# Feed-forward stage: expert rows gathered a group further ahead, mixed rows in two buffers, down products spread over the FF tiles

### What does this kernel compute?

```
h = x + mamba2(rmsnorm(x))                      # 4 x 1024 tokens, 256 wide
h = h + moe(rmsnorm(h))                         # sum of two experts' rows, weighted
x = layernorm(x + h)                            # the stage of the change starts here
gate = silu((x @ w_gate) * s_gate)              # 256 -> 1024, weights int8
up   = (x @ w_up) * s_up
y    = ((gate * up) @ w_down) * s_down          # 1024 -> 256
out  = layernorm(x + y)
```

### What was edited?

- POOL: `gather(2)` now stands ahead of the loop, and round g gathers group g + 3. The two buffers of `back` stay.
- `mixed` has two buffers, so `mix_first(g)` waits for x1 of group g - 2.
- DVE: the steps between the tiles have other places, and the second half of a group's down product is scaled, added and normalized one group later than the first half (tile 5 of the next group, then tiles 1 to 6 of the one after).
- PE: one eighth of the down product behind each of tiles 1 to 6, two behind tile 7.
- ACT: `scale2` stands at tile 7 instead of tile 3.

```diff
-        mixed = sb("mixed", [P, CH, D])
+        mixed = sb("mixed", [P, 2, CH, D])
...
             gather(0)
             gather(1)
             deviation(0, norm, "var_ready", "x1_ready", "rs_ready")
+            gather(2)
             for g in range(NG + 2):
...
-                if g + 2 < NG:
-                    gather(g + 2)
+                if g + 3 < NG:
+                    gather(g + 3)
...
-                if f == 3 and g >= 2:
+                if f == 7 and g >= 2:
                     scale2(g - 2)
...
                     unit(g, f)
-                    if g and 1 <= f <= KF // 2:
-                        down(g - 1, 2 * f - 2)
-                        down(g - 1, 2 * f - 1)
+                    if g and f:
+                        down(g - 1, f - 1)
+                    if g and f == KF - 1:
+                        down(g - 1, f)
...
-                if g:
-                    dve.wait_ge(s["x1_ready"], g)
+                if g >= 2:
+                    dve.wait_ge(s["x1_ready"], g - 1)
...
-                if f == 0:
-                    if g >= 2:
-                        y_moments(g - 2)
+                if f == 0 and g + 1 < NG:
+                    stats(g + 1, 0, mixed[:, (g + 1) % 2], "mixed_both", "mix_stats")
+                if f == 1:
                     if g + 1 < NG:
                         mix_moments(g + 1)
+                    if g >= 2:
+                        scale_down(g - 2, 1)
                 if f == 2:
                     if g + 1 < NG:
                         mix_shift(g + 1)
                     if g >= 2:
-                        y_shift(g - 2)
-                if f == 3 and 1 <= g <= NG:
-                    scale_down(g - 1, 0)
-                if f == 4 and g + 2 < NG:
-                    mix_first(g + 2)
+                        add_x1(g - 2)
+                if f == 3 and g >= 2:
+                    stats(g - 2, 1, y[:, g % 2], "y_ready", "y_stats")
+                if f == 4 and g >= 2:
+                    y_moments(g - 2)
                 if f == 5:
                     if 1 <= g <= NG:
-                        scale_down(g - 1, 1)
+                        scale_down(g - 1, 0)
                     if g + 2 < NG:
-                        mix_second(g + 2)
-                if f == 6 and 1 <= g <= NG:
-                    add_x1(g - 1)
-                if f == 7 and 1 <= g <= NG:
-                    stats(g - 1, 1, y[:, (g - 1) % 2], "y_ready", "y_stats")
-                if f == 6 and g + 1 < NG:
-                    x_parts(g + 1)
+                        mix_first(g + 2)
+                if f == 6:
+                    if g + 1 < NG:
+                        x_parts(g + 1)
+                    if g >= 2:
+                        y_shift(g - 2)
                 if f == 7 and g + 2 < NG:
-                    stats(g + 2, 0, mixed, "mixed_both", "mix_stats")
+                    mix_second(g + 2)
...
-            stats(1, 0, mixed, "mixed_both", "mix_stats")
```

More of the change, by code:

```diff
@@ L1575, in scale1 @@
                     act.wait_ge(s["y_ready"], g - X1_BUFS + 1)
-                normalize(x1[:, g % X1_BUFS], mixed, norm, "x1_ready")
+                normalize(x1[:, g % X1_BUFS], mixed[:, g % 2], norm, "x1_ready")
             def scale2(g):
@@ L1676, in mix_first @@
                 dve.wait_ge(s[f"res_in{g % 2}"], 16 * (g // 2 + 1))
-                if g:
-                    dve.wait_ge(s["x1_ready"], g)
+                if g >= 2:
+                    dve.wait_ge(s["x1_ready"], g - 1)
                 for c in range(CH):
-                    i = stt(mixed[:, c], back[:, g % 2, c, 0], share[:, 0, CH * g + c:CH * g + c + 1],
+                    i = stt(mixed[:, g % 2, c], back[:, g % 2, c, 0], share[:, 0, CH * g + c:CH * g + c + 1],
                             res[:, g % 2, c], ALU.mult, ALU.add)
@@ L1686, in mix_second @@
                 for c in range(CH):
-                    i = stt(mixed[:, c], back[:, g % 2, c, 1], share[:, 1, CH * g + c:CH * g + c + 1],
-                            mixed[:, c], ALU.mult, ALU.add)
+                    i = stt(mixed[:, g % 2, c], back[:, g % 2, c, 1], share[:, 1, CH * g + c:CH * g + c + 1],
+                            mixed[:, g % 2, c], ALU.mult, ALU.add)
                 i.then_inc(s["mixed_both"], 1)
@@ L1763, in between @@
                     if g >= 2:
-                        y_shift(g - 2)
-                if f == 3 and 1 <= g <= NG:
-                    scale_down(g - 1, 0)
-                if f == 4 and g + 2 < NG:
-                    mix_first(g + 2)
+                        add_x1(g - 2)
[3 more added lines that the diff above has]
+                    y_moments(g - 2)
                 if f == 5:
                     if 1 <= g <= NG:
-                        scale_down(g - 1, 1)
+                        scale_down(g - 1, 0)
                     if g + 2 < NG:
-                        mix_second(g + 2)
-                if f == 6 and 1 <= g <= NG:
-                    add_x1(g - 1)
-                if f == 7 and 1 <= g <= NG:
-                    stats(g - 1, 1, y[:, (g - 1) % 2], "y_ready", "y_stats")
-                if f == 6 and g + 1 < NG:
-                    x_parts(g + 1)
+                        mix_first(g + 2)
[4 more added lines that the diff above has]
+                        y_shift(g - 2)
                 if f == 7 and g + 2 < NG:
-                    stats(g + 2, 0, mixed, "mixed_both", "mix_stats")
+                    mix_second(g + 2)
             mix_first(0)
             mix_second(0)
-            stats(0, 0, mixed, "mixed_both", "mix_stats")
+            stats(0, 0, mixed[:, 0], "mixed_both", "mix_stats")
             mix_moments(0)
```

### Where does the old version spend its time?

How to read it: one execution, slowest core, us unless ns; L and a number is a source line. 1 busy time by engine, 2 the same in 40 slices (tenths; PEclk the granted TensorE clock), 3 DMA queues, 4 the chain that set the end, 5 groups by cost and what they waited for, 6 DMA issues and landing times. The chain is left out here.

```text
span 1286.4 us, 21831 instructions
## 1 busy us (share of the span) xinstructions
PE 1135.1 (88%) x7496; PEld 1001.3 (78%) x7497; DVE 687.0 (53%) x1645; ACT 620.7 (48%) x1279; POOL 369.0 (29%) x328
## 2 busy tenths in 40 slices
PE   0799999899989998899999999999999268888896
PEld 0576768686767686799999999999999247777785
DVE  3576667676767665765322332332332256777654
ACT  1664656555555543354554454454454144444453
POOL 1203133333434243464321304044000432333300
PEclk9899999999999989889999999999999678889898
DMA  2020101010202011263313133121211321121101
GB/s 104 5 70 1 38 1 66 5 67 5 70 1 70 12 43 66 82 219 134 106 41 114 41 108 112 41 106 57 98 41 48 121 72 49 49 83 49 50 18 49
DMA packets 40386, 80.88 MB, mean 63 GB/s; under 512 B 6656, under 2 KB 30080, under 8 KB 39040
## 3 DMA queue, kind: packets, MB, share of 16 engines
q1 hardware_dynamic: 22816, 34.69, 8.2%
q0 software_dynamic: 7440, 35.66, 8.1%
q10 hardware_dynamic: 10064, 9.70, 2.2%
HBM read 48.31 MB, written 30.67 MB: 61 GB/s over the span
## 5 line engine op out<-in xcount | busy, mean ns | idle before, releaser
L1320 DVE TENSOR_TENSOR e_h_lo<-e_bank,e_h_hi 128x512 fp32r<-128x512 f32 x148 | 102.1, 691 | 287.8 <-ACT e_bank L641 285.3
L973 PE MATMUL e_bank<-e_x_hi,e_w_hi 128*128 128x256 f32 x592 | 169.7, 287 | 1.5 <-issue 1.3
L990 PE MATMUL e_bank<-e_w_hi,e_h_hi 128*128 128x256 f32 x592 | 170.6, 288 | 0.0
L974 PE MATMUL e_bank<-e_x_lo,e_w_hi 128*128 128x256 f32 x592 | 168.5, 285 | 0.0
L975 PE MATMUL e_bank<-e_x_hi,e_w_lo 128*128 128x256 f32 x592 | 168.4, 285 | 0.0
L992 PE MATMUL e_bank<-e_w_hi,e_h_lo 128*128 128x256 f32 x592 | 167.6, 283 | 0.0
L991 PE MATMUL e_bank<-e_w_lo,e_h_hi 128*128 128x256 f32 x592 | 167.5, 283 | 0.0
L1639 PE MATMUL f_bank<-f_x_hi,ffn_w 128*128 128x512 f32 x256 | 113.0, 441 | 31.4 <-DVE f_x_lo L1735 28.7
L639 ACT ACTIVATE e_h_hi<-e_bank 128x512 fp32r<-128x512 f32 x148 | 88.5, 598 | 78.4 <-PE e_bank L975 74.6
L1184 DVE SCALAR_TENSOR_TENSOR conv<-raw,conv_w,conv 128x512 f32<-128x512 f32 x120 | 96.0, 801 | 41.6 <-ACT conv L559 38.6
L973 PEld LDWEIGHTS e_bank<-e_x_hi,e_w_hi 128*128 128x128 f32 x592 | 114.5, 193 | 3.1 <-issue 3.1
(11 more groups left out here) (238 smaller groups left out, 2752.6 us busy)
## 6 DMA issues: line engine op xcount, KB each, us to landing
e_stage<-in_w POOLq DMA_DIRECT2D x9, 2048.0 KB
e_x_rows<-sent_rows SPq DMA_DIRECT2D x38, 256.0 KB
back_rows<-e_y_rows ACTq DMA_DIRECT2D x37, 256.0 KB, 2.1
x_in<-in_x SPq DMA_DIRECT2D x8, 512.0 KB, 4.0
x_res_dram<-x_res SPq DMA_DIRECT2D x8, 512.0 KB, 2.9
f_res<-x_res_dram SPq DMA_DIRECT2D x8, 512.0 KB, 3.4
out<-f_out_t SPq DMA_DIRECT2D x8, 512.0 KB, 2.8
back_rows<-zeros SPq DMA_DIRECT2D x8, 256.0 KB, 3.2
```

The costliest lines, as they stand in the source:

```text
L973: mm(out, w1h[:, k, t], x_hi[:, k], start=k == 0, stop=False)
L974: mm(out, w1h[:, k, t], x_lo[:, k], start=False, stop=False)
L990: mm(out, eh_hi[:, k, t], w2h[:, k], start=k == 0, stop=False)
L1320: tt(flat(eh_lo[:, 2 * p:2 * p + 2]), h_ps[p][:], flat(eh_hi[:, 2 * p:2 * p + 2]).bitcast(F32), ALU.subtract).then_inc(es["h_lo_ready"], 1)
```

### How long did it take before?

| | us |
|---|---|
| median of 3 runs (1282.08 to 1289.09) | 1287.54 |
| the profiled execution | 1287.96 |
| its span, first to last instruction | 1286.4 |
| PE busy over the span | 1135.1 (88%) |
| DVE busy | 687.0 (53%) |
| ACT busy | 620.7 (48%) |
| POOL busy | 369.0 (29%) |

### Did it help?

Faster: a run takes 3.8% less time than it did.

The changed kernel takes 1236.35 us (median of 4 runs, 1234.94 to 1236.79), the kernel before in the same comparison 1284.88 us (4 runs, 1282.08 to 1289.09): a ratio of 0.9618 with a 95% interval of 0.9584 to 0.9652, some 48.5 us less. The forecast was 1241 us, with a range of 1235 to 1259.

A forecast was written before the change was run, and what follows sets the result against it. PE was taken to lose time in the feed-forward to waits for `f_x_lo` (28.7 us in eight) and the half clock behind them. Terms sum to -46.6 us from 1287.96 us: 1241 us, range 1235 to 1259.

The forecast's parts named there:

- start: first gather to first matmul: Feed-forward start: mix 1 waits only for its rows, no longer for x1; first matmul at about 1036.6 instead of 1038.90, -2.3 us.
- group 0: First feed-forward group: units, transposes, half clock, 1.9 us of wait and up to 0.8 for x1; 20.2 us, -4.8.
- group 1: Second feed-forward group: 23.4 us of work plus 1.6 of half clock after the wait, 25.0 us, -4.9.
- groups 2 to 6: Middle feed-forward groups without wait or half clock: 5 x 23.4 = 117.0 us, before 146.07, -29.1.
- group 7 and the last down product: End of PE's feed-forward work: 14.9 + 7.5 + 7.5 and 0.3 for the last low part, 30.2 us, -5.5.
- tail: The 10.9 us after the last matmul keep their chain: 0 change.
- The chain and the lead: From unit 5 to the next group, DVE needs 6.2 us and PE 7.5, so x's low part is 1.3 us early.
- The tight chain of `scale1` behind `add_x1`: From unit 2, `add_x1` and `scale1` take 4.8 us against PE's 6.5 to the transposes: no wait, but the tightest new chain.
- `scale2` as nothing: Moving 2.06 us of ACT work from ahead of tile 4's gate to the next group's first gate changes nothing either way.
- the first rival: Group boundaries: DVE's chain slips by 3 us, leaving a 1.91 us wait with half clock; 3.5 us x 6, 1262 us, 14%.
- The port: POOL's gathers beside DVE's mixes: rows show 0.2 us longer; the skill's two-SBUF-input lockout rule was kept as a rival.
- the rival of stretched gathers: POOL: gathers stretch and PE waits at the transposes; slower past a 3.0 us pitch, 1302 us at 3.4; 3%.

The follow-up runs named there:

- the dummies: Changed kernel with two or eight added DVE operations ahead of the first mix at tile 5 of groups 0 to 5: 1239.74 us with two, 1253.53 us with eight.
- second comparison: The changed kernel timed once more, unchanged, beside the kernel before and a version meant to be faster: 1237.20 us, ratio 0.963.
- e8b: Changed kernel with eight added DVE operations, 3.3 us in all, ahead of the first mix at tile 5 of groups 0 to 5: 1253.53 us, ratio 0.976.
- e1: Changed kernel with PE's down products put back to two eighths behind each of tiles 1 to 4: 1261.69 us, ratio 0.983.
- e4: Changed kernel with one buffer of `mixed` instead of two: 1239.64 us, ratio 0.967.
- e5: Changed kernel with `scale2` on ACT back at tile 3 behind `scale1`: 1235.84 us, ratio 0.963.
- e3: Changed kernel with the gathers put back to two groups ahead: 1287.38 us, ratio 1.004.
- e9: Changed kernel with DVE's order between the tiles put back as before: 1297.16 us, ratio 1.0102.

### Why was the prediction right?

Its steps, in us, against the trace (before as in the prediction's sum):

| step | predicted | measured |
|---|---|---|
| start: first gather to first matmul | -2.3 | 27.11 instead of 29.84: -2.7 |
| group 0 | 20.2 | 1051.08 - 1031.17 = 19.9 |
| group 1 | 25.0 | 1076.14 - 1051.08 = 25.1 |
| groups 2 to 6 | 117.0 | 1193.24 - 1076.14 = 117.1 |
| group 7 and the last down product | 30.2 | 1223.63 - 1193.24 = 30.4 |
| tail | 10.9 | 1234.4 - 1223.63 = 10.8 |
| sum of the change | -46.6 | 230.34 - 277.34 = -47.0 |

*The chain and the lead.* 6.2 us for DVE and 7.5 for PE were predicted, 6.19 and 7.53 came, and the dummies confirmed the lead from the other side. Of the 47 us of stage, 23 come back without PE's order, 50 without the gathers' distance, 57 without DVE's order. So without either of the last two nothing of the gain is left, and without PE's order about half of it stays. The second buffer of `mixed` is worth 2.3 us and the move of `scale2` nothing. No run has DVE's order or the gathers' distance alone on the kernel before.

*The 5 us between 1241 and 1236.* The sum in the stage is off by 0.4. The rest lies ahead of it: the profiled run of before, on which the sum was made, reached the first gather at 1009.06 us, that of the changed kernel at 1004.06, and the changed kernel's own second profile at 1009.36. In that untouched part the windows from 400 to 600 us show a granted clock of 0.97 in the first and 0.92 in the second profile of the changed kernel. The term that was off most is thus the base: I took one run's 1287.96 us for the kernel's time, 3.1 above the median that it was then compared with. The 1.6 us that remain are well within what that part moves from run to run. In the second comparison the two medians lie 1283.68 - 1237.20 = 46.5 us apart, where the sum gave 46.6.

*The start.* Mix 1 waited only 0.54 us for its rows; they landed 1026.10 - 1024.29 = 1.8 us after the last gather, where I had taken the full 2.6.

*Group 0.* 1.75 us for f_x_lo (1.9 predicted) and 0.47 us for x1 at the transposes (up to 0.8). The tight chain of `scale1` behind `add_x1` made no wait in any later group.

*`scale2` as nothing.* True for the groups of the middle. In the last group it does hold the last cast, and DVE with it:

```profile
1214.23 2.07 ACT L1569 ACTIVATE f_out_t<-f_y,f_norm 128x256 f32<-128x256 f32 x4
1216.20 0.62 ACT L1592 ACTIVATE f_f_hi<-f_fused 128x512 fp32r<-128x512 f32 x1
```

```profile
1216.85 0.69 DVE L1752 TENSOR_TENSOR f_f_lo<-f_fused,f_f_hi 128x512 fp32r<-128x512 f32 x1 [1.45 <-ACT f_f_hi L1592]
```

That cost PE 0.18 us, which the sum did not have.

*The clock.* The forecast's term (1.6 us after the wait at group 1) came: 0.56 in the 3.92 us from 1051.08. But the sentence that each wait draws at least 1.6 us was worked out from one stretch, behind a wait of 3.49 us, and does not hold for every shorter one, as the eight dummies showed. It stands in the price of the first rival too, a wait of 1.91 us that stays. Behind the 1.91 us of the kernel before half clock did come (0.64 from 1239.86 to 1243.00 us), so that price is not refuted.

*The port.* I went by the rows (0.2 us longer gathers) against the rule. The longest gather now takes 1.38 us, 0.43 over 0.95, and the mean of the 64 rose from 964 to 1026 ns; nothing near 3.0. The Trainium skill ("SBUF — State Buffer", section "Who interferes with whom") also says that a `tensor_tensor` has no 2-port mode and that it did not stall a DMA in their probe, unlike `tensor_copy`. The trace does not bear this out: the gathers do stretch beside one. Of the changed kernel's gathers, the eight that start while DVE still has 0.3 us or more of the product's low part to do (L1752, a `tensor_tensor` with both inputs in SBUF; see the rows of 1116.32 and 1116.45) take 1.18 to 1.38 us. The eleven that start so under `fuse` or the low part of x, which read one input from PSUM, take 0.95 to 0.96 us. So the direction of the prediction's rule of two SBUF inputs shows in the trace, and its size does not: the gathers lost 0.2 to 0.4 us, and POOL had 4.08 us to spare. The section does not name `scalar_tensor_tensor`, the form of the mixes; its sentence on two SBUF inputs would cover it. Where eight dummies and four operations of a mix stand in a row (e8b), three gathers took 2.06 to 2.47 us, so the rival of stretched gathers was less far off than this kernel alone suggests.

*A misreading.* Behind tile 4 of the kernel before stands one `scale_down`, not two as the prediction says; no term of its sum rests on it.

### What carries over to other kernels?

When one engine waits at a boundary although the engine it waits for has the room, count both sides from the last instruction that ties them: there 3.7 us of work on PE stood against DVE's chain, and spreading the same matmuls gave 7.5. Such an order is changed on all engines at once: PE's spread alone, or all of the change but DVE's order, put a producer behind an instruction that now waited later, and was slower than before; all but PE's order kept half of the gain. Sum and compare over the stage that the edit touches, since an untouched part can move the whole time by more than the last few terms.

### What did the runs show of the hardware?

- Half clock (1.2 GHz) after a wait of PE, read from the granted clock of the kept traces: behind 1.75 to 1.81 us it came in all six places (the start of group 1 in both profiles of the changed kernel, in e1, e4 and e5, and of group 2 in e8b); behind 1.72 to 1.73 us in none of four (groups 3 to 6 of e8b), nor behind the 1.64 and 0.77 us of e1. Behind 2.35 us it came in all five groups of e1 that began so (four of 27.35 to 27.52 us, with the next 2.35 in them, and one of 25.79 with 0.77, against 23.42). Whether the length of the wait or its place parts the six from the four no run shows.
- How long it lasts does not follow the wait alone: from the restart of PE some 5 us behind 8.2 us (e3), but 3.4 to 5.9 us behind the 3.48 to 4.48 us of groups 2 to 6 of the kernel before, and 3.0 to 6.2 us behind five waits of 5.95 to 5.96 us in e9.
- A gather on POOL takes 0.95 us alone (1.01 to 1.03 as the first of its eight). The longer ones are told apart by the operation of DVE that they start under: over all 13 profiles, with 0.3 us or more of that operation left, 77 of 79 gathers that start under the low part of the product (both inputs in SBUF) take 1.13 to 1.44 us, while the 125 under `fuse`, the low part of x or `scale_down` (one input in PSUM) take at most 1.03 us. Under a mix, also with both inputs in SBUF, most take 1.14 to 1.29 us, and the three of e8b 2.06 to 2.47. It cost no time here.
